# One scatter in flight per place, and four gather tiles in the last group, in the routed tail of a transformer kernel

## What was changed

The scatters' semaphores are now one for each place k, not one for each parity of the tile: the scatter of tile t to place k is issued when the scatter of tile t - 1 to the same place has landed. The gather buffer has four slots instead of two; in the last group a tile's gather waits for the add of the tile four back, in the other groups for that of the tile two back, as before.

```diff
--- before.py
+++ after.py
@@ -1869,7 +1869,7 @@
     X, mean, rstd, ident = keep["X"], keep["mean"], keep["rstd"], keep["ident"]
     wt, dest, which = keep["wt"], keep["dest"], keep["which"]
     i32 = mybir.dt.int32
-    NB, NX, NY, NS_, NO = 4, 4, 2, 2, 2
+    NB, NX, NY, NS_ = 4, 4, 2, 4
     ALL = sum(BLOCKS)
     base = [sum(BLOCKS[:g]) for g in range(len(TAIL))]
     group_of = [g for g, n in enumerate(BLOCKS) for _ in range(n)]
@@ -1915,7 +1915,7 @@
     xc_ready, multiplied, y_ready, restored, added, stored = (mem.sem(n) for n in (
         "xc_ready", "multiplied", "y_ready", "restored", "added", "stored"))
     a_loaded = [mem.sem(f"a_loaded{k}") for k in range(2)]
-    sent = [mem.sem(f"sent{s}") for s in range(NO)]
+    sent = [mem.sem(f"sent{k}") for k in range(2)]
     x_in = [mem.sem(f"x_in{k}") for k in range(NX)]
     y_out = [mem.sem(f"y_out{k}") for k in range(NY)]
     got = [mem.sem(f"got{s}") for s in range(NS_)]
@@ -1942,8 +1942,8 @@
     def wait_sent(eng, g):
 
         t0, tiles = TAIL[g]
-        for s in range(NO):
-            eng.wait_ge(sent[s], 32 * len(range(s, t0 + tiles, NO)))
+        for k in range(2):
+            eng.wait_ge(sent[k], 16 * (t0 + tiles))
 
     with nc.Block() as block:
         @block.sync
@@ -2002,18 +2002,19 @@
                     if t % TPB == 0:
                         pool.wait_ge(dest_ready, t // TPB + 1)
                     pool.wait_ge(xc_ready, t + 1)
-                    if t >= NO:
-                        pool.wait_ge(sent[t % NO], 32 * (t // NO))
                     for k in range(2):
+                        if t:
+                            pool.wait_ge(sent[k], 16 * t)
                         g_.indirect_dma_start(out=keep["xg"][g], out_offset=bass.IndirectOffsetOnAxis(ap=dest[:, k, t:t + 1], axis=0),
-                                              in_=X[:, t, :], in_offset=None).then_inc(sent[t % NO], 16)
+                                              in_=X[:, t, :], in_offset=None).then_inc(sent[k], 16)
             for g, (t0, tiles) in enumerate(TAIL):
                 quads = (base[g] + BLOCKS[g]) // NB
+                ahead = 2 if g < len(TAIL) - 1 else NS_
                 for k in range(NY):
                     pool.wait_ge(y_out[k], 16 * len(range(k, quads, NY)))
                 for t in range(t0, t0 + tiles):
-                    if t >= NS_:
-                        pool.wait_ge(added, t - NS_ + 1)
+                    if t >= ahead:
+                        pool.wait_ge(added, t - ahead + 1)
                     for k in range(2):
                         g_.indirect_dma_start(out=y_of(t, k), out_offset=None, in_=keep["yg"][g],
                                               in_offset=bass.IndirectOffsetOnAxis(ap=dest[:, k, t:t + 1], axis=0)).then_inc(got[t % NS_], 16)
```

## The computation

```python
def _L1_ffn_ref(x, router_w, expert_weights):
    TOP_K = 2
    B, S, H = x.shape
    E = router_w.shape[0]                       # 32
    T = B * S
    logits = jnp.einsum('bsh,eh->bse', x, router_w)
    rw = jax.nn.softmax(logits, axis=-1).reshape(T, E)
    x_flat = x.reshape(T, H)
    vals, idx = jax.lax.top_k(rw, TOP_K)
    w_masked = jnp.zeros_like(rw).at[jnp.arange(T)[:, None], idx].set(vals)
    # out = sum over experts e of (x_flat * w_masked[:, e]) @ expert_weights[e]
...
x = x + _L1_attn_ref(_layernorm(x, axis=-1), ...)
x = x + _L1_ffn_ref(_layernorm(x, axis=-1), L1_ffn_router_w, L1_ffn_expert_weights)
```

## Where the time went without the edit

| | us |
|---|---|
| measured, median of 3 | 2879.21 (2878.06 to 2881.93) |
| profiled execution | 2879.44, its span 2877.7 |
| first to last issue of a scatter (L2008, 128 of them) | 2401.8 to 2628.4 |
| first to last issue of a gather (L2018, 128 of them) | 2629.7 to 2869.5 |
| issue of a scatter to its landing, min / median / max | 2.4 / 3.4 / 7.0 |
| issue of a gather to its landing, min / median / max | 2.7 / 3.4 / 7.0 |

### Its profile

The page is one execution under the profiler, slowest core; times in us unless marked ns, Lnnn a source line. Parts: engine busy times, 40 slices in busy tenths (PEclk is TensorE's granted clock), DMA queues, the critical chain, the costliest instruction groups (busy, mean ns, idle before and its releaser), DMA issues. The chain is left out here.

```text
span 2877.7 us, 63228 instructions
## 1 busy us (share of the span) xinstructions
PE 2431.6 (84%) x24662; PEld 1397.9 (49%) x24666; DVE 1572.1 (55%) x2607; ACT 1797.0 (62%) x2682; POOL 734.7 (26%) x1006
## 2 busy tenths in 40 slices
PE   6888898886688889858999999999999977869970
PEld 3545555453567656533333333333333356657750
DVE  5767768577765567645455554445554338611123
ACT  3443535343555435437999999999999934447430
POOL 2203021120000047731121212112212103465355
PEclk9999999997899899978999999999999988889995
DMA  7800000001000025464756676665667235568784
GB/s 257 272 25 1 1 1 1 1 1 31 16 1 1 1 72 156 138 135 96 117 102 109 133 116 121 118 109 102 123 125 118 44 103 161 198 223 283 261 276 142
DMA packets 251996, 308.83 MB, mean 107 GB/s; under 512 B 100544, under 2 KB 180160, under 8 KB 251584
## 3 DMA queue, kind: packets, MB, share of 16 engines
q1 hardware_dynamic: 237344, 269.49, 39.5%
q0 software_dynamic: 12288, 33.57, 3.6%
q10 hardware_dynamic: 2080, 1.84, 0.2%
HBM read 157.23 MB, written 147.59 MB: 106 GB/s over the span
## 5 line engine op out<-in xcount | busy, mean ns | idle before, releaser
L1790 ACT ACTIVATE at_PT<-at_pS 128x1024 f32<-128x1024 f32 (+2 forms) x1152 | 1002.3, 1251 | 12.7 <-PE at_pS L1817 12.6
L1648 POOL TENSOR_SCALAR_AFFINE_SELECT at_PT<-at_PT 128x256 f32<-128x256 f32 (+1 forms) x384 | 195.1, 517 | 826.4 <-ACT at_PT L1790 826.0
L1817 PE MATMUL at_pS<-hd_QT,hd_KT 99*32 99x512 bf16 (+3 forms) x5120 | 318.1, 351 | 6.6 <-DVE at_QT L1762 5.1
L1817 PE MATMUL at_pS<-at_QT,at_KT 99*32 99x512 bf16 (+3 forms) x5120 | 315.0, 349 | 1.9 <-issue 0.5
L1738 DVE COPY at_OT<-at_pO 128x512 f32<-128x512 f32 x64 | 44.3, 692 | 478.5 <-PE at_pO L1835 473.8
L1835 PE MATMUL at_pO<-at_PT,at_V 128*32 128x512 f32 (+3 forms) x2560 | 287.8, 530 | 5.4 <-issue 5.1
L1835 PE MATMUL at_pO<-at_PT,hd_V 128*32 128x512 f32 (+3 forms) x2560 | 288.0, 529 | 0.0
L1817 PEld LDWEIGHTS at_pS<-hd_QT,hd_KT 99*32 99x32 bf16 x5120 | 111.3, 95 | 266.0 <-ACT at_PT L1790 173.8
L1817 PEld LDWEIGHTS at_pS<-at_QT,at_KT 99*32 99x32 bf16 x5120 | 112.3, 95 | 259.5 <-ACT at_PT L1790 168.4
L2361 PE MATMUL tl_bank<-tl_W,tl_xT 128*128 x896 | 226.2, 392 | 12.6 <-issue 11.9
L451 ACT ACTIVATE la_ft<-la_ft 128x1024 f32<-128x1024 f32 x128 | 135.3, 1057 | 161.2 <-DVE la_ft L274 160.9
(11 more groups left out here) (352 smaller groups left out, 4084.0 us busy)
## 6 DMA issues: line engine op xcount, KB each, us to landing
tl_xin<-rows_in SPq DMA_DIRECT2D x56, 512.0 KB, 5.3
rows_out<-tl_yout SPq DMA_DIRECT2D x56, 512.0 KB, 3.5
score_terms<-at_parts SPq DMA_DIRECT2D x60, 384.0 KB, 5.8
rows_in<-la_zeros SPq DMA_DIRECT2D x8, 2048.0 KB, 7.6
rotated_qk<-qk_qkT SPq DMA_DIRECT2D x16, 1024.0 KB, 4.3
at_qk<-rotated_qk SPq DMA_DIRECT2D x60, 256.0 KB, 4.2
rows_in<-la_zeros SPq DMA_DIRECT2D x4, 3072.0 KB, 11.4
values<-qk_rv SPq DMA_DIRECT2D x64, 192.0 KB, 4.6
```

The lines of the kernel that those rows point to most:

```text
L1648: nc.gpsimd.affine_select(out=d, in_=d, compare_op=ALU.is_ge, fill=0.0, base=0, pattern=of, channel_multiplier=-1).then_inc(masked, 1)
L1790: nc.scalar.activation(PT[u % 6][:, 0:banks, 0:width], pS[u % 3][:, 0:banks, 0:width], ACT.Exp, scale=HD ** -0.5).then_inc(exp_done, 1)
L1817: last = mm(pS[u % 3][r:r + 32, b, col:col + 512 - off], KT[par][0:KS, h, kb * P + r:kb * P + r + 32], QT[par][0:KS, h, c * 512 + off:(c + ...
```

## Forecast, written ahead of the run

The prediction took the kernel to be bound by the scatter where it acts, and by GpSimd's issue in the last gather. Sum: 2879 + 19 (group 1's later start) - 6 (gather) = 2892 us, range 2875 to 2912.

## On the chip

New time over old: 1.010, so slower.

The kernel with the change takes 2906.09 us (median, 2902.2 to 2915.41) against 2878.64 us (2875.22 to 2885.03) for the kernel before, timed beside it: 27.5 us slower, ratio 1.010, 95% interval 1.0086 to 1.0115.

The account below looks back on a forecast made before the run.

Parts of the forecast that it names:

- That group 1's scatters hold up the kernel, and that their period becomes a landing plus about 0.7 us: Group 1's scatters: TensorE waits on them; a tile's period becomes landing plus about 0.7, 3.1 us quiet against 2.53.
- That landings shorten to 3.5 us under traffic when fewer scatters are in flight, so that a tile takes 4.2 us there: Group 1's scatters beside group 0's traffic: landing 3.5 us, from 4.92; period 4.2 us a tile, against about 3.3.
- The time of group 1's scatters in the sum: Group 1's scatters: 78 us under traffic, 42 us quiet; last issue about 2595, not 2576; TensorE starts some 19 us later.
- That groups 0 and 2 have slack for their slower scatters: Scatters of groups 0 and 2: slack absorbs their slower pace; no time was added for them.
- That four tiles in flight save 6 us in the last gather: Last group's gather: 31 intervals of 1.25 us need 38.8 us instead of 44.4; 6 us saved with the earlier start.
- The way to the other side: Group 1's scatters: landings 2.4 us throughout, 100 us as before, only the gather's gain left, 2873 us; chance of faster 0.14.

## Looking back

### Why the prediction went the right way, and was too small

The change makes the kernel 27.5 us slower (2906.09 against 2878.64 us). The main cause is the wait ahead of each indirect scatter for the one before it to the same place, which leaves at most two scatters in flight: with that half of the change alone the kernel took 2916.5 us, and with the full change but two scatters in flight to each place it took 2865.3 us. 2892 us was forecast, 2875 to 2912: slower, as it came out, but a move of 13 us where 27.5 were measured.

**That group 1's scatters hold up the kernel, and that their period becomes a landing plus about 0.7 us.** Right where nothing else moved. In the stretch without matmuls a tile took 3.14 us (landing 2.39, then 0.75 until GpSimd starts the next), where two issues need 2.53 us; 3.1 was forecast. TensorE's idle time ahead of group 1 grew from 24.9 to 53.4 us. The Trainium skill ("DMA: Bandwidth & Descriptors", section "Anatomy of one DMA — SWDGE (gpsimd) path") fits a DMA issued by GpSimd as 2.0 us plus bytes / 436e3. Worked out from it for the 128 KB of a tile, an estimate is 2.30 us; the traces agree, with 2.39 to 2.41 us when nothing else ran. Beside group 0's loads and stores they do not: there the landings were 2.4 to 6.2 us, and the measurement decides.

**That landings shorten to 3.5 us under traffic when fewer scatters are in flight, so that a tile takes 4.2 us there.** This step failed. From 2473.01 to 2544.05, beside group 0's matmuls, 15 tiles took 71.0 us, 4.74 us each; before, 22 tiles took 73.55 us, 3.34 each. The profile gives the landing of half the scatters: their median in that stretch barely moved, 3.6 to 3.5 us, and that of group 2's scatters went from 4.2 to 4.0. So the long landings did not come from scatters queueing behind each other. And the forecast's 3.5 us, which the median of the scatters to the first place meets, is not what sets the pace: GpSimd issues in order, so a tile goes at the pace of the slower of its two landings. The nine on the chain that ended last, from 2498.67 to 2543.30, took 3.16 to 5.68 us, 4.58 in the mean. Eight of them are scatters to the second place, and behind those GpSimd started again after 0.27 us and not after 0.7, so there the landing alone was under-estimated.

**The time of group 1's scatters in the sum.** 19 us were put down for it. The forecast's own terms, 78 us under traffic and 42 us quiet, make 120 us from the first to the last issue; before, these were 97.6 us apart (2476.38 to 2574.01), which makes 22 us. The 19 came of holding a last issue "at about 2595" against 2576, which in the kernel before is where the last scatter has landed and the load starts. Measured were 122.6 us, 25.0 more than before. The slower tiles cost the sum only 2.6 us, because the slow stretch was 71 us long and not 78: that part of the nearness is luck. The stage of group 1's scatters, up to TensorE's first transpose, grew by 25.3 us. In the profiled execution 3.4 us of that were covered by an earlier start.

**That groups 0 and 2 have slack for their slower scatters.** Right for group 0: its last scatter was issued at 2467.6, and group 1's could start at 2473.0 as soon as their places were known. Wrong for group 2, the largest single miss: nothing was put down for a wait of ScalarE. ScalarE adds the mean back to the tiles in between its copies of the products, in order, and ahead of tile 48 it waits for all of group 2's scatters. They now ended at 2673 and held ScalarE for 11.8 us from 2661, and with it TensorE for 7.3 us; group 1 took 140.1 instead of 131.0 us to its stored products. With that wait made one for the tile's own two scatters, the stage took 131.9 us and the kernel 2899.1 us, 7.0 us less.

**That four tiles in flight save 6 us in the last gather.** Right. The 31 intervals between gathers fell from 44.4 to 39.0 us (1.26 each); with the gather's half of the change alone the kernel became 4.9 us faster.

The sum, put right with the stages: 25.3 for group 1's scatters, 9.1 for group 1's matmuls with ScalarE's wait in them, 5.5 + 2.3 + 0.6 back in the gathers and the end (the 2.3, in the gather of group 1, unexplained), 3.4 for an earlier start that has nothing to do with the change, is 22.6 us between the two profiled executions. The other 5 us of the medians' 27.5 are in the spread of the runs: the profiled one was at 2902.1, the others at 2902 to 2915.

**The way to the other side**, landings of 2.4 us throughout and a kernel of 2873 us, did not happen: under traffic landings stayed up to 6.2 us.

### What to carry to other kernels

An estimate of how many DMAs must be in flight is the landing (plus the issuer's restart after a wait) over the issue interval, with the landing taken from the stretch with the most traffic: here, with the long landings of about 5 us, (5 + 0.7) / 1.26 is 4.5. Two in flight cost 40.8 us against four, ScalarE's wait included; more than four was not run, so that the number is enough is not shown. Give each stream its own wait, but with depth: with two scatters in flight to each place the kernel was 7.9 us faster than with the changed gather and the old waits. And a later end of a stream has to be followed to everybody who waits for its last piece, above all an in-order engine that does other work behind that wait; a wait for a whole group where one tile would do is such a trap.

### What the runs showed of the hardware that was not expected

- The landing of a 128 KB scatter hardly depends on how many are in flight: median 3.6 us with up to four, 3.5 us with up to two, in the same stretch of traffic, over the half of the scatters whose landing the profile gives. Counted for all of them from the semaphore events in the traces, the mean in that stretch is 3.8 us before, 4.0 with up to two in flight and 4.0 with two to each place. It is 2.4 us in all three when the core's other queues stood still. What moves it is the other traffic. The Trainium skill ("DMA: Bandwidth & Descriptors", section "Latency and other measured facts") has the HBM access at 0.2 us on average and 2 us at high load, the main part of a DMA's fixed cost. The traces point the same way, a landing of 2.4 us at a DMA share of 0.23 and up to 6.2 us at 0.77, but the largest rise, 3.8 us, is more than the 1.8 us that an estimate from the page's two figures gives; they do not show which part of the landing grows.
- After a scatter's landing that GpSimd waits for, 0.75 us pass until it starts the first scatter of the next tile (landed at 2593.62, next start 2594.37), but only 0.27 us until it starts a tile's second scatter (landed at 2503.21, next start 2503.47, and seven more such places on the chain up to 2537.25). What makes the difference is open. Where it does not have to stop, it starts 0.30 us after the end of its last issue. After an add of VectorE that it waited for, it started 0.27 us later (the add from 2741.84 to 2742.33, the gather at 2742.60, in the kernel before).
